# Earlier norm and transposes of block 1's queries, and a new order of the first loads, in a gated attention and feed-forward kernel

**Profile.** How to read it: one execution, slowest core, us unless ns; L and a number is a source line. 1 busy time by engine, 2 the same in 40 slices (tenths; PEclk the granted TensorE clock), 3 DMA queues, 4 the chain that set the end, 5 groups by cost and what they waited for, 6 DMA issues and landing times.

```text
span 236.9 us, 6687 instructions; the slowest of 8 cores (232.8 to 236.9 us)
## 1 busy us (share of the span) xinstructions
PE 220.6 (93%) x2556; PEld 164.6 (69%) x2556; DVE 148.4 (63%) x463; ACT 154.8 (65%) x422; POOL 90.9 (38%) x145
## 2 busy tenths in 40 slices
PE   5948988599979999999999999999999999999995
PEld 5815445355657898886578888866788886588863
DVE  2495878849879568767997867479838403800004
ACT  3484798457779877997589879885887641133310
POOL 6421489648679658874323132223221110000000
PEclk9995999979999999999999999999999999999999
DMA  5594666761854765326013300000110000110002
GB/s 133 140 228 144 147 187 173 192 201 48 241 161 133 199 183 139 110 80 186 7 44 98 82 6 3 0 3 0 47 46 3 1 3 0 47 44 0 3 0 89
DMA packets 12335, 21.01 MB, mean 89 GB/s; under 512 B 2256, under 2 KB 2512, under 8 KB 12304
## 3 DMA queue, kind: packets, MB, share of 16 engines
q1 hardware_dynamic: 12304, 20.60, 31.1%
HBM read 13.38 MB, written 2.10 MB: 65 GB/s over the span
## 4 chain that ended last, share of the span: by engine, by line
PE 80%; DVE 7%; ACT 4%; DMA 3%; issue 2%; POOL 2%; SPq 1%; POOLq 0%; DVEq 0%; ACTq 0%
PE f_bank L927 35%; PE f_bank L946 10%; PE o_bank L974 8%; PE t_bank L1033 8%; PE s_bank L1079 6%; PE f_bank L1001 3%; DMA keys<-packed_k 3%; PE m_bank L906 3%; PE m_bank L882 2%; DVE masked L780 1%; PE f_bank L992 1%; PE f_bank L955 1%; ACT keys L568 1%; DVE stats L823 1%; ACT xt_hi L618 1%
## 5 line engine op out<-in xcount | busy, mean ns | idle before, releaser
L780 DVE CUSTOM_DVE_ANT_0 masked<-s_bank,mask 128x256 f32<-128x256 f32 (+1 forms) x128 | 61.7, 487 | 19.8 <-PE s_bank L1079 17.7
L607 ACT ACTIVATE probs_t<-t_bank 128x256 f32<-128x256 f32 (+1 forms) x128 | 54.6, 435 | 13.7 <-PE t_bank L1033 13.0
L497 POOL TENSOR_SCALAR_AFFINE_SELECT probs_t<-probs_t 128x512 f32<-128x512 f32 x48 | 31.7, 676 | 68.3 <-ACT probs_t L607 68.3
L577 ACT ACTIVATE hq<-f_bank,b_sb 128x256 fp8e4<-128x256 f32 x64 | 30.3, 474 | 34.2 <-PE f_bank L927 34.0
L1079 PE MATMUL s_bank<-keys,queries 96*128 96x256 f16 (+1 forms) x128 | 39.6, 310 | 7.4 <-DMA keys<-packed_k 2.6
L625 ACT ACTIVATE masked<-masked,nbias 128x256 f32<-128x256 f32 (+1 forms) x80 | 44.3, 554 | 0.8 <-DVE nbias L780 0.7
L1033 PE MATMUL t_bank<-queries,keys 128*128 128x128 f16 x320 | 40.0, 224 | 0.8 <-ACT queries L611 0.4
L927 PE MATMUL f_bank<-xt_hi,w_hi 128*128 128x256 f16 x256 | 38.4, 272 | 0.1
L927 PE MATMUL f_bank<-xt_hi,w_lo 128*128 128x256 f16 x256 | 38.4, 272 | 0.0
L927 PE MATMUL f_bank<-xt_lo,w_hi 128*128 128x256 f16 x256 | 38.4, 272 | 0.0
L1033 PEld LDWEIGHTS t_bank<-queries,keys 128*128 128x128 f16 x320 | 24.2, 99 | 15.1 <-issue 5.7
(11 more groups left out here) (117 smaller groups left out, 285.8 us busy)
## 6 DMA issues: line engine op xcount, KB each, us to landing
w_raw<-in_L_ffn_w SPq DMA_DIRECT2D x16, 256.0 KB, 3.3
y<-in_L_ffn_w SPq DMA_DIRECT2D x16, 256.0 KB, 3.0
x<-in_x SPq DMA_DIRECT2D x8, 256.0 KB, 4.4
ctx_sb<-in_ctx SPq DMA_DIRECT2D x8, 256.0 KB, 4.0
queries<-packed_q SPq DMA_DIRECT2D x14, 128.0 KB, 2.6
out_y<-y SPq DMA_DIRECT2D x7, 256.0 KB, 2.0
keys<-packed_k SPq DMA_DIRECT2D x12, 128.0 KB, 2.6
queries<-packed_q SPq DMA_DIRECT2D x14, 64.0 KB, 2.3
```

The lines of the kernel that those rows point to most:

```text
L497: nc.gpsimd.affine_select(out=corner, in_=corner, compare_op=ALU.is_ge, fill=0.0, base=0, pattern=[[0, GRP], [-1 if before else 1, P]], ch ...
L577: nc.scalar.activation(hq[:, f, s % 2, :], f_bank[(f + 1) % 2][:, 0:HALF * P], ACT.Relu, bias=b1_sb[:, f:f + 1], saturate=False).then_inc( ...
L607: nc.scalar.activation(probs_t[:, u % PROBS, h % GRP, 0:width * P], tile[:, 0:width * P], ACT.Exp, scale=SCALE).then_inc(expt_done, 1)
L780: nc.vector.tensor_tensor_reduce(masked[:, m % 3, 0:width * P], tile[:, 0:width * P], mask[:, col:col + width * P], scale, BIG, ALU.add, A ...
```

**Old kernel.**

| | before |
|---|---|
| time, median of 3 runs | 237.16 us (236.62 to 237.96) |
| the profiled execution | 238.64 us, span of its slowest core (core 7) 236.9 us |
| spans of the 8 cores | 232.8 to 236.9 us |
| granted TensorE clock, mean of each core | 0.976 to 0.993 |
| TensorE busy | 220.6 us, 93% |
| VectorE busy | 148.4 us, 63% |
| ScalarE busy | 154.8 us, 65% |
| GpSimd busy | 90.9 us, 38% |

**Reference program.**

```python
def attention(q, k, v):            # 16 heads of 32, over 512 positions
    w = einsum('bhnd,bhmd->bhnm', qh, kh) * scale
    w = w * mask + NEG * (1.0 - mask)        # |n - m| <= 128
    return einsum('bhnm,bhmd->bhnd', softmax(w), vh)

def ffn(x, w1, b1, w2, b2):        # width 512, hidden 2048
    hq = float_quantize(relu(x @ w1.T + b1), 4, 3)
    out = hq @ float_quantize(w2, 4, 3).T + float_quantize(b2, 5, 10)
    return float_quantize(out, 5, 10)

x = x + tanh(g_xattn) * attention(layernorm(x), ctx_1024, ctx_1024)
x = x + tanh(g_ffn) * ffn(layernorm(x), w1, b1, w2, b2)
```

**Change tried.** Block 1's statistics, norm and both halves are computed ahead of slot 0, its queries are transposed in slot 1 instead of slot 7, and block 2's keys in slot 6 instead of slot 8. Block 1's x is loaded third and its context behind a wait for block 0's context; block 3's x and picks and b1 are loaded in slot 9. Three w1 tiles, the gates and b2 are issued ahead of the packed rows; the fourth w1 tile goes in slot 9. The gates, b1 and b2 have semaphores of their own.

```diff
--- before.py
+++ after.py
@@ -69,7 +69,7 @@
 STATS1_AT, NORM1_AT, Q_HI_AT, Q_LO_AT = QT_AT - 7, QT_AT - 5, QT_AT - 4, QT_AT - 2
 KT_AT = -24
 K_HI_AT, K_LO_AT = KT_AT - 6, KT_AT - 5
-Q_LATER = {1: 11, 2: 8}
+Q_LATER, K_LATER = {1: 5, 2: 8}, {2: -2}
 
 FFN_AT = HEADS * (HALF - 1) + XT_AT + 2
 FFN1_RATE, FFN2_RATE = 8, 4
@@ -80,6 +80,8 @@
 SPREAD = 9
 MERGED = 2
 W1_AT, W1_STEP = 12, 4
+W1_FIRST = (0, 1, 2, 9)
+AFTER_KEYS = 9
 W2_AT, W2_STEP = FFN_AT - 4, 2
 BULK_AT, BULK_STEP = 16, 8
 
@@ -92,7 +94,7 @@
 
 def key_due(t, at, blocks):
 
-    return [n for n in range(K_DIRECT, blocks) if t == at + HEADS * n]
+    return [n for n in range(K_DIRECT, blocks) if t == at + HEADS * n + K_LATER.get(n, 0)]
 
 
 def query_due(t, at, blocks):
@@ -230,7 +232,8 @@
         m_bank = bank("m_bank")
 
 
-        consts_ready, small_in = sem("consts_ready"), sem("small_in")
+        consts_ready, gates_in = sem("consts_ready"), sem("gates_in")
+        b1_in, b2_in = sem("b1_in"), sem("b2_in")
         ones_ready, nmax_ready = sem("ones_ready"), sem("nmax_ready")
         picks_landed = [sem(f"picks_landed{i}") for i in range(BLK)]
         gates_ready, b2_ready = sem("gates_ready"), sem("b2_ready")
@@ -378,26 +381,36 @@
 
         @block.sync
         def _(sp):
-            sp.dma_start(x1_of(0), x_rows[0]).then_inc(x_landed[0], 16)
-            sp.dma_start(ctx_of(0), ctx_rows[0]).then_inc(ctx_landed[0], 16)
-            for n in range(1, BLK):
+            def load_x(n):
+                sp.dma_start(x1_of(n), x_rows[n]).then_inc(x_landed[n], 16)
+
+            def load_ctx(n):
                 sp.dma_start(ctx_of(n), ctx_rows[n]).then_inc(ctx_landed[n], 16)
-                if n == 1:
-                    sp.wait_ge(ctx_landed[n], 16)
-                sp.dma_start(x1_of(n), x_rows[n]).then_inc(x_landed[n], 16)
-                if n == 1:
-                    for kb in range(2):
-                        sp.dma_start(keys[ROWS:P, kb, :, :], picks).then_inc(picks_landed[kb], 16)
-                elif n == 2:
-                    for kb in range(2, BLK):
-                        sp.dma_start(keys[ROWS:P, kb, :, :], picks).then_inc(picks_landed[kb], 16)
-
-            for i, gate in enumerate((g_xattn, g_ffn)):
-                sp.dma_start(gates[:, i:i + 1], gate.rearrange("(a n) -> a n", a=1).broadcast_to([P, 1])).then_inc(small_in, 16)
-            sp.dma_start(b1_sb[:], b1t).then_inc(small_in, 16)
-            sp.dma_start(norm2[:, 1, :], b2.rearrange("(a n) -> a n", a=1).broadcast_to([P, D])).then_inc(small_in, 16)
+
+            def load_picks(kb):
+                sp.dma_start(keys[ROWS:P, kb, :, :], picks).then_inc(picks_landed[kb], 16)
+
+            load_x(0)
+            load_ctx(0)
+            load_x(1)
+            sp.wait_ge(ctx_landed[0], 16)
+            load_ctx(1)
+            load_ctx(2)
+            load_picks(0)
+            load_picks(1)
+            load_x(2)
+            load_ctx(3)
 
             for t in CLOCK:
+                if t == 0:
+                    for i, gate in enumerate((g_xattn, g_ffn)):
+                        sp.dma_start(gates[:, i:i + 1], gate.rearrange("(a n) -> a n", a=1).broadcast_to([P, 1])).then_inc(gates_in, 16)
+                    sp.dma_start(norm2[:, 1, :], b2.rearrange("(a n) -> a n", a=1).broadcast_to([P, D])).then_inc(b2_in, 16)
+                    load_picks(2)
+                if t == AFTER_KEYS:
+                    load_x(3)
+                    load_picks(3)
+                    sp.dma_start(b1_sb[:], b1t).then_inc(b1_in, 16)
 
                 for n in key_due(t, KT_AT + 2, BLOCKS):
                     if n >= K_DIRECT:
@@ -427,7 +440,7 @@
                         sp.dma_start(x1_of(n), x_rows[n]).then_inc(x_landed[n], 16)
 
                 for f in range(FT):
-                    if t == max(0, W1_AT + W1_STEP * (f - W1_STAGES) + 2):
+                    if t == (W1_FIRST[f] if f < W1_STAGES else W1_AT + W1_STEP * (f - W1_STAGES) + 2):
                         if f >= W1_STAGES:
                             sp.wait_ge(w1_lo_done, 2 * (f - W1_STAGES + 1))
                         sp.dma_start(w1_stage(f), w1t[f]).then_inc(w1_landed[f % W1_STAGES], 16)
@@ -481,7 +494,12 @@
             pool.wait_ge(veps1_done, 1)
             nc.gpsimd.tensor_tensor(rstd1[:, 0:1], veps1[:, 0:1], mhalf[:], ALU.pow).then_inc(rstd1_done, 1)
             k_lo(0)
+            pool.wait_ge(veps1_done, 2)
+            nc.gpsimd.tensor_tensor(rstd1[:, 1:2], veps1[:, 1:2], mhalf[:], ALU.pow).then_inc(rstd1_done, 1)
             k_lo(1)
+            pool.wait_ge(q_hi_done, 2)
+            nc.gpsimd.tensor_tensor(q_split[:, 1, :, 1, :], by_head(norm1[:]), q_split[:, 1, :, 0, :],
+                                    ALU.subtract).then_inc(q_lo_done, 1)
             for t in CLOCK:
 
                 for n in key_due(t, K_LO_AT, BLOCKS):
@@ -551,6 +569,8 @@
                 hs = heads_of(pairs)
                 nc.scalar.activation(q_split[:, 0, hs, 0, :], by_head(norm1[:])[:, hs], ACT.Copy).then_inc(done, 1)
             k_hi(1)
+            act.wait_ge(norm1_done, 2)
+            nc.scalar.activation(q_split[:, 1, :, 0, :], by_head(norm1[:]), ACT.Copy).then_inc(q_hi_done, 1)
             q_odd_copy(FIRST, qT_first, q_odd_first)
             k_odd_copy(0, FIRST, kT_first, k_odd_first)
             k_odd_copy(1, FIRST, kT_first, k_odd_first)
@@ -574,10 +594,12 @@
                     for f in range(FT):
                         if t == ffn1_done_at(s, f) + 1:
                             act.wait_ge(ffn1_done, s * FT + f + 1)
+                            if s == 0 and f == 0:
+                                act.wait_ge(b1_in, 16)
                             nc.scalar.activation(hq[:, f, s % 2, :], f_bank[(f + 1) % 2][:, 0:HALF * P], ACT.Relu,
                                                  bias=b1_sb[:, f:f + 1], saturate=False).then_inc(hq_done, 1)
-                if t == 12:
-                    act.wait_ge(small_in, 64)
+                if t == 20:
+                    act.wait_ge(gates_in, 32)
                     nc.scalar.activation(tg[:], gates[:], ACT.Tanh).then_inc(gates_ready, 1)
 
                 for n, g, u in unit(t, ONES_LAG + 1, BLOCKS):
@@ -664,21 +686,33 @@
                 dve.wait_ge(odd, n + 1)
                 nc.vector.tensor_copy(both(keys[2 * DH:3 * DH, n], pairs), both(keys[DH:2 * DH, n], pairs)).then_inc(done, by)
 
-            dve.wait_ge(x_landed[0], 16)
-            nc.vector.bn_stats(stats1[:, 0, :], x1_of(0)).then_inc(stats1_done, 1)
-            dve.wait_ge(stats1_done, 1)
-            nc.vector.bn_aggr(aggr1[:, 0, :], stats1[:, 0, :]).then_inc(aggr1_done, 1)
-            dve.wait_ge(aggr1_done, 1)
-            nc.vector.tensor_scalar(veps1[:, 0:1], aggr1[:, 0, 1:2], EPS, None, ALU.add).then_inc(veps1_done, 1)
-            dve.wait_ge(rstd1_done, 1)
-            nc.vector.tensor_scalar(norm1[:], x1_of(0), aggr1[:, 0, 0:1],
-                                    rstd1[:, 0:1], ALU.subtract, ALU.mult).then_inc(norm1_done, 1)
+            def early_stats(n):
+
+                dve.wait_ge(x_landed[n], 16)
+                nc.vector.bn_stats(stats1[:, n, :], x1_of(n)).then_inc(stats1_done, 1)
+                dve.wait_ge(stats1_done, n + 1)
+                nc.vector.bn_aggr(aggr1[:, n, :], stats1[:, n, :]).then_inc(aggr1_done, 1)
+                dve.wait_ge(aggr1_done, n + 1)
+                nc.vector.tensor_scalar(veps1[:, n:n + 1], aggr1[:, n, 1:2], EPS, None, ALU.add).then_inc(veps1_done, 1)
+
+            def early_norm(n):
+
+                dve.wait_ge(rstd1_done, n + 1)
+                if n > 0:
+                    dve.wait_ge(q_lo_done, n)
+                nc.vector.tensor_scalar(norm1[:], x1_of(n), aggr1[:, n, 0:1],
+                                        rstd1[:, n:n + 1], ALU.subtract, ALU.mult).then_inc(norm1_done, 1)
+
+            early_stats(0)
+            early_norm(0)
+            early_stats(1)
             dve.wait_ge(norm1_done, 1)
             for pairs, ready, done in ((FIRST, q_hi_first, q_lo_first), (SECOND, q_hi_done, q_lo_done)):
                 hs = heads_of(pairs)
                 dve.wait_ge(ready, 1)
                 nc.vector.tensor_tensor(q_split[:, 0, hs, 1, :], by_head(norm1[:])[:, hs], q_split[:, 0, hs, 0, :],
                                         ALU.subtract).then_inc(done, 1)
+            early_norm(1)
             q_even_copy(FIRST, qT_first, q_even_first)
             k_even_copy(0, FIRST, kT_first, k_even_first)
             q_third_rows(FIRST, q_even_first, q_odd_first, q_rows_first, 1)
@@ -704,8 +738,8 @@
                         ).then_inc(q_packed, 1)
                 if t == 0:
                     dve.wait_ge(consts_ready, 8)
-                if t == 14:
-                    dve.wait_ge(small_in, 64)
+                if t == 19:
+                    dve.wait_ge(b2_in, 16)
                     nc.vector.tensor_copy(b2_q[:], norm2[:, 1, :]).then_inc(b2_ready, 1)
 
                 for n in due(t, OUT_COPY_AT):
```

**Forecast.** It took TensorE, busy in 93% of the span, to bound the kernel. 3.5 us of work removed, less 0.8 us, plus 0.7 us from the clock, gave 3.4 us net and a forecast of 233.8 us, range 231.4 to 236.0 us.

**After the run.** Run time went down by 1.5%.

The kernel after the change takes 234.26 us (median of 4 runs, 233.98 to 234.84), the kernel before 237.56 us in the same comparison. The ratio is 0.9845, with a 95% interval of 0.98 to 0.9889: faster by 1.6%.

What follows compares the result with a forecast made beforehand.

Steps and rivals of the forecast that it cites:

- The work leaves the path: Ahead of slot 8: 1.7 us of VectorE work and 1.8 us of high and low halves go, together 3.5 us.
- took 0.8 us back: Deducted because VectorE must still do eight reductions, two copies of keys and both packed copies before slot 8.
- The room ahead of the first scores: Before the first scores: block 1's statistics, normalization and halves fit where VectorE idles 2.50 us before its first query copy.
- The other side named in the forecast: Block 1's context lands 3 us late, first scores slip equally, key wait grows 1 us: about 237.8 us; slower 0.06.
- The low clock, 0.7 us: Near 18 to 22 us, granted clock 0.50: a shorter time at that level returns an estimated 0.7 us.
- The loads: At the start: the new order should land block 1's rows by about 6 us and its context by about 9.
- as it is: The wait for block 3's keys, 2.6 us on the profiled core, was kept unchanged, its transfer moving with the rest.
- The forecast's sum for block 1's work: Ahead of slot 8: 3.5 us removed, 0.8 us taken back, 0.7 us from the clock; net 3.4 us.
- the forecast's 3.4 us: Whole kernel: the predicted net gain, after the deduction and the clock estimate.

**Why the prediction was right.**

**The main cause.** The 1.6% come from two parts that need each other: block 1's norm and split leave the slots 0 to 7, where VectorE is the busy engine (3.88 us of 4 from 14 to 18 us on core 7 before the change), and the new order of the loads keeps bulk transfers out of the way of what slots 12 to 16 need, above all block 2's packed keys. (In a slot every engine does its part for one head; the first transposed scores stand in slot 8, and slot 16 opens block 1's scores, which need block 2's keys.) Block 1's work moved alone gives a ratio of 0.9975 (0.9931 to 1.0019), the loads alone 1.0001 (0.9983 to 1.0019), the two together, with the keys left in slot 8, 0.9841 (0.9795 to 0.9886), and the whole change 0.9845 (0.98 to 0.9889). Which part of the new order does it is only partly shown: with block 3's rows and picks and b1 (392 KB) put back ahead of the packed rows the ratio is 0.9911 (0.9879 to 0.9942), and key waits of 0.5 to 3.0 us return on six cores.

**The work leaves the path: right, but smaller.** The forecast took 3.5 us of vector, scalar and GpSimd work out of the slots ahead of slot 8 and took 0.8 us back, 2.7 us net. On the two cores whose clock stayed at 1.00 there before, slot 8 came 6.7 us behind the first scores and comes 4.7 us behind them now: the work is worth 2.0 us. On core 7, from which the forecast was read, it came 8.0 us behind and comes 4.7 us behind, 3.3 us less, but that holds the clock too. The medians of the 8 cores are 7.1 and 4.7 us, 2.4 us less.

**The room ahead of the first scores: right.** VectorE still idles 1.95 us there. The other side named in the forecast, block 1's context landing 3 us late, did not come: its high half starts on ScalarE at 8.17 us on the slowest core, against 7.19 us on the slowest core before, and the first scores start at 13.3 us on the median core both times.

**The low clock, 0.7 us: of the right order.** Before the change the clock fell to 0.50 on six cores, and on these slot 8 came 7.1 to 8.0 us behind the first scores, against 6.7 us on the two where it stayed at 1.00: 0.4 us on four of them, 0.8 us on one and 1.3 us on core 7. These are differences between cores and no test. The run meant as one, with more filling matmuls, kept the clock at 1.00 everywhere, but the added matmuls themselves put slot 8 at 7.2 us and more; the kernel took 236.97 us, ratio 0.9977 (0.9938 to 1.0016), not to be told from no gain. What the clock is worth at the end of the kernel stays open.

**The loads: the step that failed.** The forecast saw the order of loads only as what feeds block 1's norm early, and counted one wait for keys, block 3's 2.6 us, "as it is"; that wait measured 1.5 us after the change. It left out that slot 16 comes sooner too (4.1 us, from 28.3 to 24.2 us on the median core), and that block 2's keys then have to land sooner, though six cores of the kernel before already waited for them there, 0.3 to 1.3 us. With block 1's work moved and the old loads, those keys queue behind bulk loads, their last transfer takes 5.48 us, TensorE waits 2.5 us in slot 16, and its clock is then at 0.50 for the next 4 us; ScalarE had stopped 0.9 us for the small loads before that. That core ends at 235.1 us, and one of the same run without the wait at 229.0 us. As the time is that of the slowest core, the kernel took 236.85 us, beside 237.13 us before the change. The forecast's sum for block 1's work would have promised this kernel its 3.4 us as well. It came out near (234.26 us against 233.8) since the change holds the second part too. The Trainium skill's page "DMA: Bandwidth & Descriptors", section "Queues, rings and completion order", says that the transfers that SyncE issues share one row of rings, and that each DMA engine takes descriptors in ring order; the trace is in keeping with that, with keys of 128 KB landing in 4.5 us behind a full queue, and in 2.6 us after the change, where block 3's rows and picks come after them.

**Given back later.** On the median core 3.5 us were won by the first ReLU of the feed-forward part and 2.05 us at the last. Cores 0 and 1, which had a stretch of lower clock near 100 us (below), took 2.6 and 4.3 us longer from the first to the last ReLU than core 4, and the rest at most 1.1 us longer. The waits for packed keys that are left (0.9 to 2.5 us on five cores) come before the first ReLU. That the net by medians, 3.3 us, is the forecast's 3.4 us is in part chance.

**What to carry to other kernels.**

When work is taken off the start of a pipeline, ask which transfer the next stage waits for and whether it still lands in time: the same move gave a ratio of 0.9975 (0.9931 to 1.0019), not to be told from no gain, with the old order of the loads, and 0.9841 (0.9795 to 0.9886) with the new one. Issue small transfers that a near stage needs ahead of large ones that a far stage needs, and look at every core, as the one that waits longest sets the time. Ask too where an engine stops in its own order for a load that it needs only much later, as ScalarE did for the gates. To price a low granted clock, compare cores of one run that kept it with cores that lost it; matmuls added to hold it up cost time of their own, and here gave no gain that could be told from none.

**What the runs showed of the hardware.**

A wait can cost more than its length: with block 1's work alone moved, core 1 was already 1.6 us behind core 2 of the same run when it came to slot 16 (0.15 us from the start, and ScalarE stopped 0.9 us for the small loads). It waited 2.5 us for keys, its clock went to 0.50 (1.2 GHz), and at the start of the next stage (the first feed-forward input) it stood 6.1 us behind core 2, which had not waited (50.3 and 44.2 us). So some 2.0 us came on top of the wait, as an estimate from these numbers. The Trainium skill's page "TensorE: Matmul & The Clock Gate", section "HAM oscillation — how this bites in real kernels", tells of the same pattern of a DMA wait and then a cold clock; this trace agrees.

TensorE without any idle time also got a lower clock. Windows of core 0 after the change, and then of core 4 in the same run:

```profile
95.00:100.00 5.00, 5.00 (x53) 4.16 (x54) 2.44 (x9) 4.12 (x15) 3.03 (x5) 0.81 0.46 123
100.00:105.00 5.00, 5.00 (x53) 3.62 (x46) 3.06 (x11) 3.40 (x13) 1.86 (x3) 0.81 0.49 141
```

```profile
95.00:100.00 5.00, 5.00 (x64) 4.20 (x62) 3.13 (x11) 4.23 (x15) 3.32 (x5) 1.00 0.40 102
```

Cores 0 and 1 had 0.81 from about 94 to 109 us, and cores 2 and 3 of the same die 1.00. From the first ReLU to the last, core 0 took 155.2 us and core 4 152.6 us, 2.6 us less. In the profiled run of the kernel before no core has such a stretch. The Trainium skill's page "TensorE: Matmul & The Clock Gate", section "Seeing it yourself", tells of a peak-current limit that takes a whole die to 13/16 of the clock. The level agrees (13/16 is 0.8125), the reach does not: here two cores of four had it. What set it off stays open.
